# Attention and mixture-of-experts layer on one core: values masked on TensorE, window contexts on token rows, statistics of later tiles joined to those of x1

## The chip, the core and the metric

One core of one Trainium2 chip runs the whole layer in one launch. The metric is the device time of the launch in microseconds. All of it is fp32 but for a few products in fp32r and bf16. Engines are named as the profile names them: PE (TensorE), DVE (VectorE), ACT (ScalarE), POOL (GpSimd) and SP (SyncE, which only starts transfers here).

## What is computed

32 sequences of 256 tokens with 128 channels; 16 heads of 8 channels; windows of 32 tokens that begin every 128 tokens, after one global token at the front of each sequence; 8 experts, the best 2 of each token.

```python
q, k, v = (ln(x) @ Wq + bq), (ln(x) @ Wk + bk), (ln(x) @ Wv + bv)      # heads of 8
gctx = softmax(q[:, :1] k^T * scale) @ v                # the global token, over all 256 tokens
widx = arange(num_windows)[:, None] * 128 + arange(32)  # in the tokens behind the global one
ctx  = softmax(q[:, 1:][widx] k[:, 1:][widx]^T * scale) @ v[:, 1:][widx]
x1   = x + concat([gctx, scatter(ctx)]) @ Wo + bo
g    = ln(x1) @ gate                                    # 8 logits, top two, softmax of the two
out  = x1 + sum over the two experts of weight * (silu(ln(x1) @ w0) * (ln(x1) @ w1)) @ wo
```

## The kernel before

The 8192 tokens are 16 tiles of 512: two sequences, or four chunks of 128 token rows, each with one window. Two phases follow one another.

The first phase (the loop over `s`, 18 steps) is a software pipeline written out by hand, in each engine's own order. In step `s` tile `s` is transposed and projected, tile `s-1` goes through its softmaxes, contexts and output projection, and tile `s-2` through its second normalisation and the gate. Waits are semaphores, and an engine runs its instructions strictly as written. The order of PE in a step: window scores L841 and global scores L849, L851 of `s-1`, transposes of x L815 of `s`, transposes of x2 L911 of `s-2`, projections of queries and keys L822, L823 and of values L828 of `s`, gate logits L917 of `s-2`, transposes of the global probabilities L860 and the window contexts L869, L873 of `s-1`, the folded keys L836 of `s`, the global mix L881 and its projection L888 of `s-1`, for every second step the ranking of the tokens L928 to L937, and the output projection L897 to L901 of `s-1`.

Windows and heads are handled with masks. The four windows' queries are copied four times by ACT with a mask of the head's place in its group (`q_heads`, L418), the keys four times with a mask of the group (`k_groups`, L421). So one product of 128x128 per window has all 16 heads' scores: partitions are (place in group, query), columns (group, key). DVE's transpose of 32x32 blocks (L586) turns the exponentials into `wpT`, with (place in group, key) on the partitions and (window, group, query) along them.

Values: ACT writes the 32 window tokens four times side by side (`xT_win`, L408), PE multiplies these 128 columns by Wv (L828), and DVE masks the product by head (`spread_v`, L560) into `v_heads`. The context L869 then is a product of 32 value channels by 32 queries for each window and group, that leaves channels on partitions 32c; L873 sums the exponentials with `head_rows` as weights, so that each sum stands in all 8 channels of its head. DVE takes the reciprocal of 128x128 sums (L598) and multiplies it into `C` (L600). `C` is the stationary operand of the output projection.

Statistics: DVE works out mean and variance of tile `s+1` of x (`statistics1`, L532 to L543) after the global context and ahead of `add_attention` (L614), which waits for the output projection. Those of x1 (`statistics2`) stand right behind `add_attention`. POOL raises the variance to the power -0.5 (L280, L287); ACT normalises x (L398), DVE normalises x1 (`normalise2`, L553), which is what L911 transposes.

The second phase runs the experts over 140 blocks of 128 rows gathered in DRAM. It isn't touched by the change.

Of the kernel before, what the change touches and what calls it, by code (L numbers as in the profile page):

```python
# [5 lines left out]
def preln_attention_moe_kernel(  # L6
# [39 lines left out]
    QC = WIN + 1  # L46
    GR = 32
    ROUND = 12582912.0
# [29 lines left out]
    with ctx:  # L78
# [6 lines left out]
        def sem(name):  # L85
# [29 lines left out]
        xn1 = sb("xn1", [P, 2, NB, E])  # L115
        xT, xT_win = sb("xT", [P, 2, TOK]), sb("xT_win", [P, NB, 4, WIN])
# [3 lines left out]
        v_heads = sb("v_heads", [P, 2, NB, E])  # L120
# [8 lines left out]
        den_rec = sb("den_rec", [P, NB * WIN])  # L129
# [37 lines left out]
        w_hi_ready, w_lo_ready = sem("w_hi_ready"), sem("w_lo_ready")  # L167
        (stats1_ready, scale1_ready, xn1_ready, T1_done, xT_ready, QK_done, q_first_ready, qk_ready,
# [4 lines left out]
         CT_done, C_ready, mix_done, gmix_ready, Z_done, zctx_ready, O_done, x1_ready) = (  # L173
            sem(n) for n in ("S_done", "G_done", "ws_ready", "gshift_ready", "wp_ready", "pg_ready", "wpT_ready",
                             "diag_ready", "PGT_done", "pgT_ready", "CT_done", "C_ready", "mix_done", "gmix_ready",
# [24 lines left out]
        def batch_at(s):  # L200

            for m, tiles in enumerate(BATCHES):
                if tiles[-1] + 2 == s:
                    return m
            return None

# [7 lines left out]
        STEPS = NT + 2  # L214
# [59 lines left out]
        def _(pool):  # L274
# [66 lines left out]
            scale1(0)  # L341
# [13 lines left out]
            pool.drain()  # L355
            g.tensor_tensor(in_group[:], head_mask[:, 0:4], head_mask[:, 4:8], ALU.add)
# [3 lines left out]
            g.tensor_tensor(in_group[:], in_group[:], head_mask[:, 12:16], ALU.add)  # L360
            pool.drain()
# [3 lines left out]
            pending = []  # L365
            for s in range(STEPS):
                if has(s - 2):
                    scale2(s - 2)
                for _n in range(min(2, len(pending))):
                    scatter(*pending.pop(0))  # L370
                if has(s):
                    spread_q_first(s)
                for _n in range(min(2, len(pending))):
                    scatter(*pending.pop(0))
                if 4 <= s < 4 + NE:
                    rest_weights(s - 4)
                if has(s + 1):
                    scale1(s + 1)
                if s == 0:
                    later_constants()  # L380
                m = batch_at(s)
                if m is not None:
                    c0, n = chunks_of(m)
                    pending += [(m, c) for c in range(c0, c0 + n)]
            for m, c in pending:
                scatter(m, c)
# [4 lines left out]
        def _(act):  # L391
            s_ = nc.scalar

            def normalise1(t):
                act.wait_ge(scale1_ready, t + 1)
                need(act, mix_done, t - 1)
                for j in range(NB):
                    last = s_.activation(xn1[:, t % 2, j], XP[:, t * NB + j, X1:X1 + E], ACT.Identity,  # L398
                                         scale=rstd1[:, j:j + 1], bias=shift1[:, j:j + 1])
                last.then_inc(xn1_ready, 1)  # L400

            def keep_xT(t):
                act.wait_ge(T1_done, t + 1)
                need(act, G_done, t - 1)
                need(act, V_done, t)
                s_.activation(xT[:, t % 2], F[:, 0], ACT.Identity)
                win = F[:, 0].rearrange("p (j q) -> p j q", q=P)[:, :, 1:QC]
                s_.activation(xT_win[:], win.unsqueeze(2).broadcast_to([P, NB, 4, WIN]), ACT.Identity).then_inc(xT_ready, 1)  # L408

            def keep_qk(t):  # L410
                act.wait_ge(QK_done, t + 1)
                need(act, q_glob_ready, t)
                q = F[:, 0, 0:NB * QC].rearrange("p (j q) -> p j q", q=QC)
                k = F[:, 0, NB * QC:NB * QC + NB * WIN].rearrange("p (j q) -> p j q", q=WIN)
                s_.activation(q_first[:], q[:, 0:NB:2, 0], ACT.Identity, bias=Bq[:, 0:1]).then_inc(q_first_ready, 1)
                need(act, S_done, t)
# [7 lines left out]

            def keep_U(t):
# [4 lines left out]
            def exps(t):  # L430
                act.wait_ge(ws_ready, t + 1)
                need(act, wpT_ready, t)
                s_.activation(wp[:], ws[:], ACT.Exp, scale=SCALE).then_inc(wp_ready, 1)
                act.wait_ge(gshift_ready, t + 1)
                need(act, PGT_done, t)
                s_.activation(pg[:], F[0:NS * GR, 3, 0:SEQ], ACT.Exp, scale=SCALE, bias=gshift[:, 0:1],
                              accum_out=gsum[:, 0:1]).then_inc(pg_ready, 1)

# [47 lines left out]
            for s in range(STEPS):  # L486
                if has(s - 1):
                    exps(s - 1)
# [10 lines left out]
                if has(s):  # L499
                    keep_qk(s)  # L500
# [6 lines left out]
                if 3 <= s < 3 + NE:  # L507
                    split_weights(s - 3)
                m = batch_at(s)
# [4 lines left out]
                if m is not None:  # L514
                    keep_base(m)
            for r in range(2):
# [10 lines left out]
        def _(dve):  # L527
            v = nc.vector

            def statistics(t, stats, mv, var):  # L530
# [5 lines left out]
                dve.drain()  # L536
                return v.tensor_scalar(var[:], mv[:, :, 1], EPS, None, ALU.add)  # L537

            def statistics1(t):
                dve.wait_ge(x_in[t], 16)  # L540
                need(dve, scale1_ready, t)
                statistics(t, stats1, mv1, var1)
                v.tensor_scalar(minus_mean[:], mv1[:, :, 0], -1.0, None, ALU.mult).then_inc(stats1_ready, 1)  # L543
# [12 lines left out]

            def spread_v(t):
                dve.wait_ge(V_done, t + 1)
                need(dve, CT_done, t - 1)
                v.tensor_tensor(v_heads[:, t % 2].rearrange("p w (c r) -> p (w c) r", r=GR),  # L560
                                F[:, 1].rearrange("p (w r) -> p w r", r=GR),
                                head_rows[:].unsqueeze(1).broadcast_to([P, NB * HG, GR]), ALU.mult).then_inc(v_heads_ready, 1)
# [20 lines left out]
            def turn_probs(t):  # L583
                dve.wait_ge(wp_ready, t + 1)
                need(dve, CT_done, t)
                v.transpose(wpT[:], wp[:]).then_inc(wpT_ready, 1)  # L586
                dve.wait_ge(pg_ready, t + 1)
# [6 lines left out]
            def window_context(t):  # L594
                dve.wait_ge(CT_done, t + 1)
                need(dve, O_done, t)
                n = NB * WIN
                v.reciprocal(den_rec[:], F[:, 4, n:2 * n])  # L598
                dve.drain()
                v.tensor_tensor(C[:, :, 1:QC], F[:, 4, 0:n].rearrange("p (w q) -> p w q", q=WIN),  # L600
                                den_rec[:].rearrange("p (w q) -> p w q", q=WIN), ALU.mult).then_inc(C_ready, 1)

            def global_context(t):
                dve.wait_ge(Z_done, t + 1)
                n = NS * GR
# [154 lines left out]
            statistics1(0)  # L760
            dve.wait_ge(masks_ready, 1)
            for s in range(STEPS):
                m = batch_at(s)
# [5 lines left out]
                if has(s - 1):  # L769
                    turn_probs(s - 1)  # L770
                if has(s):
                    spread_v(s)
                if s == 0:
                    split_bias()
                if s == 1:
                    dve.wait_ge(pool_consts, 1)
                if has(s - 2):
# [3 lines left out]
                if has(s - 1):  # L781
                    window_context(s - 1)
                if m is not None:
# [3 lines left out]
                if has(s + 1):  # L787
                    statistics1(s + 1)
# [5 lines left out]
                if s == 1:  # L794
                    segments()
# [12 lines left out]
        def _(pe):  # L808
            mm = nc.tensor.matmul

            def turn_x1(t):
                pe.wait_ge(xn1_ready, t + 1)
                need(pe, qk_ready, t)
                for j in range(NB):
                    last = nc.tensor.transpose(F[:, 0, j * P:(j + 1) * P], xn1[:, t % 2, j], ident[:])  # L815
# [9 lines left out]
            def project_v(t):  # L825
                need(pe, U_ready, t)
                for w in range(NB):
                    last = mm(F[:, 1, w * E:(w + 1) * E], xT_win[:, w].rearrange("p g k -> p (g k)"), Wv[:], start=True, stop=True)  # L828
# [34 lines left out]
            def window_context(t):  # L863
# [3 lines left out]
                for w in range(NB):  # L867
                    for c in range(HG):
                        mm(F[32 * c:32 * (c + 1), 4, w * WIN:(w + 1) * WIN], v_heads[:, t % 2, w, 32 * c:32 * (c + 1)],  # L869
                           wt[:, w, c], start=True, stop=True)  # L870
                n = NB * WIN
                for c in range(HG):
                    last = mm(F[32 * c:32 * (c + 1), 4, n:2 * n], head_rows[:], wt[:, :, c], start=True, stop=True)  # L873
                last.then_inc(CT_done, 1)

            def mix_global(t):
                pe.wait_ge(pgT_ready, t + 1)
                need(pe, x1_ready, t)
                for b in range(NS):
                    for c in range(SEQ // P):  # L880
                        last = mm(F[:, 5, b * GR:(b + 1) * GR], xn1[:, t % 2, b * 2 + c], pgT[:, c, b * GR:(b + 1) * GR],  # L881
# [109 lines left out]
            turn_x1(0)  # L991
# [3 lines left out]
            for s in range(STEPS):  # L995
# [3 lines left out]
                if has(s) and s > 0:  # L999
# [13 lines left out]
                if has(s - 1):  # L1013
                    mix_global(s - 1)
                    project_mix(s - 1)
                m = batch_at(s)
# [44 lines left out]
```

## Time and profile before

| | us |
|---|---|
| median of three runs (576.65 to 578.66) | 578.06 |
| the profiled execution, its own time | 576.51 |
| its span, first to last instruction | 574.8 |

Busy times of the engines in that span: PE 483.6 us (84%), PE's weight loads 389.3, DVE 322.4 (56%), ACT 256.9 (45%), POOL 255.9 (45%). The page's slices show two stretches: the first phase, to about 325 us, with few transfers and a granted clock of PE between 0.5 and 0.9, and the second, with a clock of 0.9 or more and transfers throughout.

Such a profile is read by stage. The engines run one step's work side by side, so what matters is which wait of the engine that sets the pace ends last. A clock of 0.5 in the rows means 1.2 GHz, 1.0 means 2.4 GHz. An fp32 product is recorded as two instructions, so x8 on a line are four products. A group's time reaches from the start of its first instruction to the end of its last; as matmuls are pipelined, the next group's start is the better measure of how long PE was held.

### The profile page before, as it was taken

Reading aid. Unit: us, or ns where it says so; the run is one execution under the profiler, and the core shown is the slowest. Engines: PE = TensorE matmul, PEld = TensorE weight load, DVE = VectorE, ACT = ScalarE, POOL = GpSimd, SP = SyncE. Lnnn points to the kernel's source line nnn. Section 1 sums busy time; section 2 is a strip of 40 time slices with the busy share of each in tenths; the row PEclk is TensorE's granted clock in tenths of the full one; section 3 lists DMA queues with packets and bytes.
Section 4 is the critical chain, followed back from the end, with each engine's and each line's share of the span. In section 5 each row is a group of like instructions: output and inputs, shape, how many; then the busy total and the mean of one; then the engine's idle time right before and its main releaser. Section 6 shows DMA issues by size and latency. Waiting matters only on the chain.

```text
span 574.8 us, 12118 instructions
## 1 busy us (share of the span) xinstructions
PE 483.6 (84%) x3319; PEld 389.3 (68%) x3319; DVE 322.4 (56%) x1368; ACT 256.9 (45%) x802; POOL 255.9 (45%) x313
## 2 busy tenths in 40 slices
PE   3769898988888798898875299989999499999994
PEld 2647765767676586676654178778888288888883
DVE  1574566677667656566654445545555155555552
ACT  4524444455654435525410055545555155555552
POOL 3211044355453433423333526655666346665665
PEclk9965665686766757657655579999999799999999
DMA  7840001011110001001110246776553334444440
GB/s 199 212 139 2 1 20 39 20 39 38 38 38 21 22 36 38 30 10 38 38 39 28 87 130 180 217 216 189 168 177 109 96 99 134 127 131 126 117 124 17
DMA packets 43712, 50.69 MB, mean 88 GB/s; under 512 B 7018, under 2 KB 37998, under 8 KB 43646
## 3 DMA queue, kind: packets, MB, share of 16 engines
q1 hardware_dynamic: 34974, 28.65, 19.0%
q0 software_dynamic: 8672, 21.25, 10.4%
q8 instruction: 29, 0.48, 0.3%
q14 instruction: 37, 0.30, 0.2%
HBM read 26.25 MB, written 24.82 MB: 89 GB/s over the span
## 4 chain that ended last, share of the span: by engine, by line
issue 37%; PE 34%; POOL 15%; SPq 4%; POOLq 3%; DMA 3%; DVE 2%; ACT 1%; DVEq 0%
POOL low_rows L297 9%; PE F L986 8%; PE F L971 6%; PE F L973 5%; PE F L972 5%; PE F L978 4%; POOLq L281 3%; PE F L956 2%; POOL W L302 2%; SPq L242 2%; POOL rstd L287 1%; SPq L238 1%; SPq L243 1%; DMA high_rows<-xg 1%; POOL high_rows L308 1%
## 5 line engine op out<-in xcount | busy, mean ns | idle before, releaser
L746 DVE TENSOR_TENSOR hid<-sil,F 128x256 f32<-128x256 f32 x140 | 59.0, 422 | 96.9 <-ACT sil L473 96.9
L473 ACT ACTIVATE sil<-F 128x256 f32<-128x256 f32 x140 | 53.6, 383 | 102.1 <-PE F L973 102.1
L308 POOL DMA_INDIRECT high_rows<-xg x70 | 68.1, 972 | 56.8 <-DVE xg L757 29.5
L986 PE MATMUL F<-W,hT 128*128 x560 | 89.2, 282 | 3.0 <-ACT hT L483 1.7
L308 POOL DMA_INDIRECT out_dram<-xg x70 | 67.9, 970 | 51.8 <-issue 30.2
L986 PEld LDWEIGHTS F<-W,hT 128*128 128x128 f32 x560 | 73.4, 191 | 5.8 <-issue 4.4
L297 POOL DMA_INDIRECT low_rows<-XP,dst x64 | 63.9, 999 | 19.6 <-issue 19.6
L971 PE MATMUL F<-W,x_hi 128*128 x140 | 69.2, 495 | 1.4 <-DVE x_lo L750 1.3
L973 PE MATMUL F<-W,x_lo 128*128 x140 | 56.4, 403 | 0.0
L972 PE MATMUL F<-W,x_hi 128*128 x140 | 56.2, 402 | 0.0
L483 ACT ACTIVATE hT<-F 128x256 f32<-128x256 f32 x140 | 54.8, 392 | 2.5 <-PE F L978 2.5
L398 ACT ACTIVATE xn<-XP,shift,rstd 128x128 f32<-128x128 f32 x64 | 26.4, 482 | 66.1 <-POOL shift L282 66.1
L978 PE MATMUL F<-ident,hid 128*128 128x128 f32 x280 | 53.4, 272 | 0.0
L280 POOL TENSOR_TENSOR rstd<-var,half_power 128x4 f32<-128x4 f32 x16 | 16.5, 1033 | 79.4 <-DVE minus_mean L543 79.4
L956 PE MATMUL F<-ident,xg 128*128 128x128 f32 x140 | 39.7, 284 | 14.1 <-DMA xg<-low_rows 8.0
L757 DVE SCALAR_TENSOR_TENSOR xg<-F,xg 128x128 f32<-128x128 f32 x140 | 48.1, 343 | 6.2 <-PE F L986 6.0
L478 ACT ACTIVATE x_hi<-F 128x128 fp32r<-128x128 f32 x140 | 38.1, 272 | 22.2 <-PE F L956 22.0
L750 DVE TENSOR_TENSOR x_lo<-F,x_hi 128x128 fp32r<-128x128 f32 x140 | 39.8, 284 | 14.4 <-ACT x_hi L478 14.3
L287 POOL TENSOR_TENSOR rstd<-var,half_power 128x4 f32<-128x4 f32 x16 | 16.2, 1011 | 61.6 <-DVE var L537 61.6
L911 PE MATMUL F<-ident,XP 128*128 128x128 f32 x64 | 15.1, 379 | 33.4 <-DVE XP L553 33.4
L978 PEld LDWEIGHTS F<-ident,hid 128*128 128x128 f32 x280 | 35.0, 140 | 12.0 <-issue 0.2
L911 PEld LDWEIGHTS F<-ident,XP 128*128 128x128 f32 x64 | 9.7, 189 | 39.3 <-DVE XP L553 39.3
(205 smaller groups left out, 946.9 us busy)
## 6 DMA issues: line engine op xcount, KB each, us to landing
xg<-low_rows SPq DMA_DIRECT2D x70, 130.0 KB, 2.5
xg<-high_rows SPq DMA_DIRECT2D x70, 130.0 KB, 2.0
XP<-_attn_hidden_states_dram SPq DMA_DIRECT2D x16, 256.0 KB, 5.1
W_in<-in_L_ffn_w_kernel_dram SPq DMA_DIRECT2D x2, 1024.0 KB, 8.8
low_rows<-pad_rows SPq DMA_DIRECT2D x9, 130.0 KB, 1.9
high_rows<-pad_rows SPq DMA_DIRECT2D x9, 130.0 KB, 2.4
high_rows<-xg POOLq DMA_INDIRECT x70, 2.8
out_dram<-xg POOLq DMA_INDIRECT x70, 2.3
```

The lines of the kernel that those rows point to most:

```text
L297: g.indirect_dma_start(rows[0], bass.IndirectOffsetOnAxis(ap=dst[:, c:c + 1], axis=0), XP[:, c], None, bounds_check=NROWS - 1, oob_is_err= ...
L308: g.indirect_dma_start(to, bass.IndirectOffsetOnAxis(ap=xg[:, q, col:col + 1].bitcast(u32), axis=0), src, None, bounds_check=last, oob_is_ ...
L473: s_.activation(sil[:, b % NUP], UP[:, b % NUP, 0:H], ACT.Silu).then_inc(sil_ready, 1)
L483: s_.activation(hT[:, b % 2], HT[:, b % 2, 0:H], ACT.Copy).then_inc(hT_ready, 1)
L746: v.tensor_tensor(hid[:, b % NUP], sil[:, b % NUP], UP[:, b % NUP, H:2 * H], ALU.mult).then_inc(hid_ready, 1)
L757: v.scalar_tensor_tensor(xg[:, q, X1:ROW], Y[:, 0:E], xg[:, q, col:col + 1], xg[:, q, X1:ROW], ALU.mult, ALU.add).then_inc(y_ready, 1)
L956: nc.tensor.transpose(XT[:, b % 2, 0:P], xg[:, q, XN:XN + E], ident[:]).then_inc(XT_done, 1)
L971: mm(UP[:, b % NUP], x_hi[:, b % NUP], hi, start=True, stop=False)
L972: mm(UP[:, b % NUP], x_hi[:, b % NUP], lo, start=False, stop=False)
L973: mm(UP[:, b % NUP], x_lo[:, b % NUP], hi, start=False, stop=True).then_inc(UP_done, 1)
L978: last = nc.tensor.transpose(HT[:, b % 2, c * P:(c + 1) * P], hid[:, b % NUP, c * P:(c + 1) * P], ident[:])
L986: last = mm(Y[:, 0:E], hT[:, b % 2, c * P:(c + 1) * P], w2_[:, bass.ds(expert * (HC * E) + c * E, E)], start=(c == 0), stop=(c == HC - 1))
```

## The change

Six edits, all in the first phase.

1. The copy `xT_win` and DVE's `spread_v` are gone. `Wv_heads` holds Wv four times, each with the columns of one place in the groups and zeros elsewhere. PE multiplies, per window, the 32 window tokens by each of the four, into partitions 32i. A new `keep_v` on ACT copies the 128x512 result into `v_heads`, ahead of `keep_qk`.
2. `v_heads` has four further columns per group, set once by POOL, with the sums' mask. The window context is turned round: `wpT` is the stationary operand and `v_heads` with its 36 columns the moving one, into partitions 32w. Queries are on the rows, sums in columns 32 to 35. The products L873 are gone.
3. DVE takes the reciprocal of 128x16 sums and multiplies into `ctx_rows`; PE transposes this once (`turn_context`, behind `mix_global`), and ACT copies it into `C` (`keep_context`, behind `keep_mix`).
4. The statistics of x run three tiles ahead: tiles 0 to 2 before the loop, tile `t+3` inside `statistics2(t)`.
5. `xn1` has three buffers. `scale1` on POOL stands behind `spread_q_first`; the scatters of four chunks follow it. The splitting of the experts' weights comes three steps later.
6. `segments` moves from the end of step 1 to ahead of the window context, `later_constants` from step 0 to step 1, `scale1(0)` behind the masks, the first transposes behind those of Wk.

```diff
             def keep_xT(t):
-                need(act, V_done, t)
-                s_.activation(xT[:, t % 2], F[:, 0], ACT.Identity)
-                win = F[:, 0].rearrange("p (j q) -> p j q", q=P)[:, :, 1:QC]
-                s_.activation(xT_win[:], win.unsqueeze(2).broadcast_to([P, NB, 4, WIN]), ACT.Identity).then_inc(xT_ready, 1)
+                need(act, V_done, t - 1)
+                s_.activation(xT[:, t % 2], F[:, 0], ACT.Identity).then_inc(xT_ready, 1)
...
+            def keep_v(t):
+                act.wait_ge(V_done, t + 1)
+                need(act, CT_done, t - 1)
...
+                s_.activation(v_heads[:, t % 2, :, :, 0:4 * D].rearrange("p w c r -> p (w c) r"),
+                              F[:, 1].rearrange("p (w r) -> p w r", r=4 * D), ACT.Identity).then_inc(v_heads_ready, 1)
...
+            def keep_context(t):
+                act.wait_ge(TR_done, t + 1)
+                need(act, O_done, t)
...
+                s_.activation(C[:, :, 1:QC], F[:, 4, CT:CT + NB * WIN].rearrange("p (w q) -> p w q", q=WIN),
+                              ACT.Identity).then_inc(C_ready, 1)
...
@@ ACT, step s @@
                 if has(s):
+                    keep_q_first(s)
+                    keep_v(s)
                     keep_qk(s)
...
                 if has(s - 1):
                     keep_mix(s - 1)
+                    keep_context(s - 1)
...
@@ DVE @@
             def statistics2(t):
+                u = t + AHEAD1
+                if has(u):
+                    dve.wait_ge(x_in[u], 16)
+                    spread(u, stats1)
+                dve.drain()
+                spread(t, stats2)
+                dve.drain()
+                gather(stats2, mv2)
+                if has(u):
+                    gather(stats1, mv1)
                 need(dve, scale2_ready, t)
                 dve.drain()
-                statistics(t, stats2, mv2, var2).then_inc(stats2_ready, 1)
+                v.tensor_scalar(var2[:], mv2[:, :, 1], EPS, None, ALU.add).then_inc(stats2_ready, 1)
+                if has(u):
+                    leave1(u)
...
             def window_context(t):
                 dve.wait_ge(CT_done, t + 1)
-                need(dve, O_done, t)
-                n = NB * WIN
-                v.reciprocal(den_rec[:], F[:, 4, n:2 * n])
-                dve.drain()
-                v.tensor_tensor(C[:, :, 1:QC], F[:, 4, 0:n].rearrange("p (w q) -> p w q", q=WIN),
-                                den_rec[:].rearrange("p (w q) -> p w q", q=WIN), ALU.mult).then_inc(C_ready, 1)
+                need(dve, TR_done, t)
+                ctx_v = F[:, 4, 0:HG * VC].rearrange("p (c r) -> p c r", r=VC)
+                v.reciprocal(ctx_rec[:], ctx_v[:, :, 4 * D:VC])
+                dve.drain()
+                v.tensor_tensor(ctx_rows[:].rearrange("p (c g d) -> p c g d", c=HG, d=D),
+                                ctx_v[:, :, 0:4 * D].rearrange("p c (g d) -> p c g d", d=D),
+                                ctx_rec[:].unsqueeze(3).broadcast_to([P, HG, 4, D]), ALU.mult).then_inc(rows_ready, 1)
...
@@ DVE, step s @@
-                if has(s):
-                    spread_v(s)
...
-                if has(s + 1):
-                    statistics1(s + 1)
...
@@ PE @@
             def project_v(t):
...
                 for w in range(NB):
-                    last = mm(F[:, 1, w * E:(w + 1) * E], xT_win[:, w].rearrange("p g k -> p (g k)"), Wv[:], start=True, stop=True)
+                    keys = xT[:, t % 2, w * P + 1:w * P + QC]
+                    for i in range(4):
+                        last = mm(F[WIN * i:WIN * (i + 1), 1, w * E:(w + 1) * E], keys, Wv_heads[:, i], start=True, stop=True)
...
             def window_context(t):
...
                 for w in range(NB):
                     for c in range(HG):
-                        mm(F[32 * c:32 * (c + 1), 4, w * WIN:(w + 1) * WIN], v_heads[:, t % 2, w, 32 * c:32 * (c + 1)],
-                           wt[:, w, c], start=True, stop=True)
-                n = NB * WIN
-                for c in range(HG):
-                    last = mm(F[32 * c:32 * (c + 1), 4, n:2 * n], head_rows[:], wt[:, :, c], start=True, stop=True)
+                        last = mm(F[WIN * w:WIN * (w + 1), 4, c * VC:(c + 1) * VC], wt[:, w, c], v_heads[:, t % 2, w, c],
+                                  start=True, stop=True)
...
+            def turn_context(t):
+                pe.wait_ge(rows_ready, t + 1)
+                nc.tensor.transpose(F[:, 4, CT:CT + E], ctx_rows[:], ident[:]).then_inc(TR_done, 1)
...
                 if has(s - 1):
                     mix_global(s - 1)
+                    turn_context(s - 1)
                     project_mix(s - 1)
```

## Rows read from the trace of the kernel before

**Rows 1.** Busy time by stretch; columns: stretch, length, engines' busy us, clock, DMA share, GB/s.

```profile
50.00:340.00 290.00, 236.08 (x1742) 181.69 (x1743) 178.18 (x852) 119.77 (x333) 109.19 (x126) 0.63 0.11 36
```

**Rows 2.** Waits of PE from 60 to 310 us: total, times, longest.

```profile
PE F L911 <- DVE XP L553: 24.1, 14, 2.7
```

**Rows 3.** PE's timeline, a step at the high clock: start, us, engine, line, [idle before].

```profile
222.62 0.66 PE L911 MATMUL F<-ident,XP 128*128 128x128 f32 x4 [1.33 <-DVE XP L553]
...
226.06 0.46 PE L869 MATMUL F<-wpT,v_heads 128*32 128x32 f32 x32
...
226.71 0.43 PE L836 MATMUL F<-q_glob,WkT 128*128 128x64 f32 x2
227.17 1.14 PE L881 MATMUL F<-pgT,xn 128*128 128x32 f32 x8
...
230.02 0.58 PE L897 MATMUL F<-bias,ones_b 3*128 3x512 bf16 x1 [0.70 <-DVE C L609]
```

**Rows 4.** PE's timeline, a step at the low clock.

```profile
201.55 1.12 PE L911 MATMUL F<-ident,XP 128*128 128x128 f32 x4 [2.54 <-DVE XP L553]
...
203.33 1.92 PE L828 MATMUL F<-Wv,xT_win 128*128 128x128 f32 x8
205.03 1.72 PE L917 MATMUL F<-G,x2T 128*128 128x8 f32 x8
...
207.72 0.65 PE L869 MATMUL F<-wpT,v_heads 128*32 128x32 f32 x32
...
208.73 0.69 PE L836 MATMUL F<-q_glob,WkT 128*128 128x64 f32 x2
209.21 1.86 PE L881 MATMUL F<-pgT,xn 128*128 128x32 f32 x8
```

**Rows 5.** PE's timeline, a step whose clock rises midway.

```profile
98.67 1.12 PE L911 MATMUL F<-ident,XP 128*128 128x128 f32 x4 [1.34 <-DVE XP L553]
...
104.36 1.11 PE L881 MATMUL F<-pgT,xn 128*128 128x32 f32 x8
```

**Rows 6.** PE's timeline, a low step without ranking, mix to output projection.

```profile
49.36 1.86 PE L881 MATMUL F<-pgT,xn 128*128 128x32 f32 x8
...
52.93 0.58 PE L897 MATMUL F<-bias,ones_b 3*128 3x512 bf16 x1 [0.70 <-DVE C L609]
```

**Rows 7.** DVE's timeline, from the output projection's end to what L911 waits for.

```profile
216.97 0.69 DVE L614 TENSOR_TENSOR XP<-XP,F 128x512 f32<-128x512 f32 x1 [1.77 <-PE F L901]
217.75 0.87 DVE L532 BATCH_NORM_STATS2 stats<-XP 128x6 f32<-128x128 f32 x4
218.69 0.38 DVE L535 BATCH_NORM_AGGREGATE mv<-stats 128x2 f32<-128x6 f32 x4
...
219.25 0.69 DVE L568 TENSOR_REDUCE wmax<-F 128x16 f32<-128x512 f32 x1
...
221.47 1.10 DVE L553 TENSOR_SCALAR XP<-XP,mv,rstd 128x128 f32<-128x128 f32 x4
...
224.79 0.69 DVE L560 TENSOR_TENSOR v_heads<-F,head_rows 128x512 f32<-128x512 f32 x1 [1.24 <-PE F L828]
```

**Rows 8.** ACT's timeline in the same step.

```profile
222.04 0.58 ACT L406 ACTIVATE xT<-F 128x512 f32<-128x512 f32 x1
222.51 0.58 ACT L408 ACTIVATE xT_win<-F 128x512 f32<-128x512 f32 x1
...
224.06 1.50 ACT L418 ACTIVATE q_heads<-F,bq_group,in_group 128x128 f32<-128x128 f32 x4
225.43 1.52 ACT L421 ACTIVATE k_groups<-F,bk_group,group_rows 128x128 f32<-128x128 f32 x4
226.80 0.32 ACT L442 ACTIVATE pgT<-F 128x128 f32<-128x128 f32 x1
```

**Rows 9.** DVE's timeline, first and last instruction of the segment constants.

```profile
35.43 0.20 DVE L664 CAST count_f<-count_i 128x96 f32<-128x96 int32 x1
...
38.22 0.22 DVE L694 TENSOR_SCALAR before<-before,same_role 32x16 f32<-32x16 f32 x1
```

More of the change, by code:

```diff
@@ L46, in preln_attention_moe_kernel @@
     QC = WIN + 1
+    VC = 4 * D + 4
     GR = 32
+    CT = 256
     ROUND = 12582912.0
@@ L198, in tile_rows, with batch_ending, batch_with @@
             return XP[:, t * NB:(t + 1) * NB, c:c + n]
-        def batch_at(s):
+        def batch_ending(t):
             for m, tiles in enumerate(BATCHES):
-                if tiles[-1] + 2 == s:
+                if tiles[-1] == t:
                     return m
             return None
+        def batch_with(t):
+            return next(m for m, tiles in enumerate(BATCHES) if t in tiles)
         def chunks_of(m):
@@ L355, in _ @@
             pool.drain()
+            for b in range(2):
+                last = g.tensor_copy(v_heads[:, b, :, :, 4 * D:VC].rearrange("p w c r -> p (w c) r"),
+                                     head_rows[:, 0:GR:D].unsqueeze(1).broadcast_to([P, NB * HG, 4]))
+            last.then_inc(v_consts, 1)
             g.tensor_tensor(in_group[:], head_mask[:, 0:4], head_mask[:, 4:8], ALU.add)
@@ L364, in _ @@
             g.tensor_tensor(bk_group[:], group_rows[:], Bk[:].broadcast_to([P, HG]), ALU.mult).then_inc(masks_ready, 1)
-            pending = []
-            for s in range(STEPS):
+            scale1(1)
+            for s in range(NT + LAST):
                 if has(s - 2):
                     scale2(s - 2)
-                for _n in range(min(2, len(pending))):
-                    scatter(*pending.pop(0))
                 if has(s):
                     spread_q_first(s)
[L373 to L376, printed above, removed]
-                if has(s + 1):
+                if has(s + 1) and s > 0:
                     scale1(s + 1)
-                if s == 0:
+                if s == 1:
                     later_constants()
[L381 to L386, printed above, removed]
+                if has(s - 4):
+                    for c in range((s - 4) * NB, (s - 3) * NB):
+                        scatter(batch_with(s - 4), c)
+                if 7 <= s < 7 + NE:
+                    rest_weights(s - 7)
             for b in range(NBLK):
@@ L485, in _ @@
             normalise1(0)
-            for s in range(STEPS):
+            for s in range(NT + LAST):
                 if has(s - 1):
-                    exps(s - 1)
+                    exp_windows(s - 1)
+                    exp_global(s - 1)
                 if has(s):
@@ L758, in keep_y @@
                                        ALU.mult, ALU.add).then_inc(y_ready, 1)
[L760 to L763, printed above, removed]
+            v.memset(Wv_heads[:], 0.0)
+            for t in range(AHEAD1):
+                statistics1(t)
+                if t == 0:
+                    dve.wait_ge(small_in, 9 * 16)
+                    for i in range(4):
+                        last = v.tensor_copy(Wv_heads[:, i].rearrange("p (c g d) -> p c g d", c=HG, d=D)[:, :, i],
+                                             Wv[:].rearrange("p (c g d) -> p c g d", c=HG, d=D)[:, :, i])
+                    last.then_inc(wv_ready, 1)
+            split_bias()
+            for s in range(NT + LAST):
                 if has(s - 1):
@@ L814, in turn_x1 @@
                 for j in range(NB):
-                    last = nc.tensor.transpose(F[:, 0, j * P:(j + 1) * P], xn1[:, t % 2, j], ident[:])
+                    last = nc.tensor.transpose(F[:, 0, j * P:(j + 1) * P], xn1[:, t % 3, j], ident[:])
                 last.then_inc(T1_done, 1)
@@ L994, in _ @@
             mm(F[0:1, 6, 0:E], Bv[:], Wo[:], start=True, stop=True).then_inc(bias_done, 1)
-            for s in range(STEPS):
+            for s in range(NT + LAST):
                 if has(s - 1):
@@ L998, in _ @@
                     score_global(s - 1)
-                if has(s) and s > 0:
+                if has(s):
                     turn_x1(s)
```

89 lines of the change are left out of this document (50 added, 39 removed).

## The prediction

> **What bounds the kernel now.** I read the busy times by stretch first. From 50 to 340 us PE is busy for 236.08 of 290 us, more than any other engine, at a mean granted clock of 0.63 [rows 1]. The change touches this phase alone: in the second phase no instruction moves, and I carry its time over unchanged. Next come PE's waits. One stands out: ahead of L911, the transposes of x2, PE waits for `normalise2` on DVE, 24.1 us in 14 steps, 2.7 at most [rows 2]. So a step is one closed loop. PE runs without a break from L911 to the end of the transposes of x; beside its last part DVE goes from the output projection's end through `add_attention`, the statistics of x1, two score reductions and `normalise2`, and PE waits for that. Both arcs are on the path. The reader should see that ahead of L911 it isn't PE that ends last, and that everywhere else nearly always it is.
>
> The clock decides how long PE's arc is. From L911 to the global mix L881 it is 4.55 us where the clock is high (222.62 to 227.17) [rows 3], 7.66 where it is low (201.55 to 209.21) [rows 4], and 5.69 where it rises midway (98.67 to 104.36) [rows 5]. Of the 14 steps with a full set of work, six are like the first (4.55 or 4.56), four like the second (7.66), four like the third (5.69 to 6.11). The wait ahead of L911 sorts them: all the low ones follow a wait of 2.5 us or more, as the 2.54 of rows 4; the ten others follow 1.33 to 1.64, as in rows 3 and 5.
>
> **Part 1: the statistics of x go onto the loop's DVE arc.** Before, they stood ahead of `add_attention`, and DVE still waited 1.77 us there for PE (row of L614) [rows 7]: they were free. Now the four BATCH_NORM instructions of tile t+3 run between `add_attention` and those of x1. Four take 0.87 us from start to end, 0.79 counted as spacing, plus 0.09 for one more drain. Four more aggregates follow (0.38 from start to end, 0.29 as spacing) ahead of the variance, and two small operations stand ahead of the window scores; between the end of the aggregates and L568 there is 0.18 for a drain and one such operation [rows 7], so I give the two 0.16. Sum 0.79 + 0.09 + 0.29 + 0.16 = 1.33 us per step. DVE has no idle time from L614 to L553, so nothing covers it. PE's answer is a longer wait, which hides nothing either, as its next work needs x2. It happens for tiles 3 to 15, 13 times: **17.3 us**. POOL's power comes 1.2 us later too, but DVE's score work still covers it. What becomes earlier (x normalised sooner by ACT) removes a wait that PE hardly has.
>
> **Part 2: the values' copy delays ACT.** At the high clock ACT is already exactly as late as PE: its copy of the global probabilities starts at 226.80, and PE's mix, which needs it, at 227.17 [rows 3, 8]. The eight masked copies ahead of it take 224.06 to 226.80, 2.74 us. Now `keep_v` stands ahead of them and waits for the values' product; DVE's `spread_v`, which waited for the same, started at 224.79, 2.17 us after L911 [rows 7]. A copy of 128x512 holds ACT for 0.47 to 0.58 us (xT and xT_win) [rows 8]. So: 2.17 + 0.55 + 2.74 + 0.32 = 5.8 us after L911 for the mix, instead of 4.55: **+1.25 us**. The removed `xT_win` gives nothing back: it ended at 223.09, when PE was still in its own transposes. Who is queued behind: all of ACT's step, and behind `pgT` PE's mix, its projection and the output projection.
>
> At the low clock the values' product is issued by 205.03, 3.48 us after L911 [rows 4], and ends some 0.2 later: ACT would be ready at about 3.7 + 0.55 + 2.74 + 0.3 = 7.3 us, and PE itself sets the mix.
>
> **Part 3: PE's own work.** Values: 16 products of 32 columns instead of four of 128, four side by side, so the streamed columns are as many; I add 0.2 us for the switch to narrow products and back, with 0 to 0.5 as ends. Context: before, 16 + 4 narrow products held PE for 0.65 us (226.06 to 226.71) or, low, 1.01 (207.72 to 208.73) [rows 3, 4]; neighbours had different column groups (32c). Now the output's place is 32w and the inner loop runs over c, so four neighbours use one column group and I expect them one behind the other. Low clock: four full products of the values hold PE for 1.70 us (203.33 to 205.03), 0.213 per instruction of 128 columns [rows 4]; 36 columns make 0.060, and 32 instructions 1.92 us. With a drain, 2.1 instead of 1.01: **+1.1 us**, at the high clock +0.5. Upper end: weights (32 of 128 columns of a load; the mix holds PE for some 0.21 per instruction with 128 loaded [rows 4], so 0.053) not hidden behind streaming, 32 x 0.113 = 3.6 us, +2.8. Lower end: all four column groups busy, 0.5 us, -0.4. I take the middle one, since the mix's 0.21 is all load, with its 32 streamed columns hidden. The one transpose and ACT's copy of the context run beside the mix's own copy, its projection and the mask, 1.5 us: nothing, at most 0.3. The shorter reciprocal (128x16) is off the path, as PE waits for the global context.
>
> The Trainium skill bears on the order of these products (TensorEngine Tiling (Array Packing), Key Properties): different tiles can load and multiply in parallel, and changing the tiling mode drains the engine. By this, neighbours on one tile share no time, and the values' product pays a drain that full products don't.
>
> Low steps therefore go from 7.66 to 7.66 + 0.2 + 1.1 = 8.96 us to the mix; PE's sum at the high clock (3.44 + 0.2 + 1.15 + 0.46 = 5.25) stays under ACT's 5.8.
>
> **Part 4: the clock.** With 1.33 us more, a wait ahead of L911 is never under 2.66. Every step that had 2.5 or more ran this stretch at the low clock. I expect the six high steps to be lost, and some to rise midway: four did so out of ten; of fourteen I take five. The Trainium skill says the same of the gate in general (TensorE: Matmul & The Clock Gate, What's actually happening): throttled is the default, and activity releases it.
>
> All low: six steps 6 x (8.96 - 4.55) = 26.5; four mixed 4 x 8.96 - 23.5 = 12.3; four low 5.2; the last context 1.1: 45.1 us. From mix to output projection a low step takes 3.57 us (49.36 to 52.93) [rows 6], a high one 2.85 [rows 3]: ten times 0.72, 7.2. With part 1: 69.6. Five steps that rise midway get 8.96 - 7.3 + 0.7 = 2.4 back each: -12. **Sum +57.6 us.** Start: `segments`, 3.0 us on the path (35.43 to 38.44) [rows 9], moves ahead of the first context, where it has to wait for constants that come later; I book zero, -3 to +3. Its own time 576.5 + 57.6 = 634.1; the median is 1.5 above the profiled run: 635.7, **636 us**.
>
> **The rivals.**
> - *Clock as now.* The same delays, but the high steps stay high, since what counts may be PE's dense work ahead of the wait and not the wait: 17.3 + 14 x 1.25 + 1.1 = 35.9, so 614 (602 to 624). For it: ten of 14 steps reach the high clock now.
> - *Context wholly serial.* Loads not hidden: 1.7 us more in some 14 steps, 24 us: 660. For it: nothing; against it: the mix, whose stream hides.
> - *Context side by side after all.* Then low steps are ACT's, 7.5 us: nine steps by 1.45, some 623. It lies in the range.
> - *Faster.* PE's arc shrinks and alone sets the step: the context saves 0.4, the ranking steps start 0.8 sooner by the shorter reciprocal, the queries 0.5 without `xT_win`: 15 x 0.8 = 12 us, 566. It decides only if DVE has 1.33 us to spare ahead of L553 and ACT 1.25 ahead of `pgT`. The 24.1 us wait and the 0.37 us between `pgT` and the mix speak against it.
> - *No change.* The delays are covered by work I read wrongly: 578.
>
> **How the numbers follow.** Forecast (622 to 652) 0.55; clock as now 0.28; wholly serial 0.10; faster 0.05; no change 0.02. Range 600 to 656: it holds the first two and the side-by-side context and leaves out the serial one and both below. This kernel's measurements tell 0.3% (1.7 us) from no change. Slower 0.93, same 0.02, faster 0.05.
>
> **What would show it.** Part 1: eight BATCH_NORM in a row behind L614 and a wait ahead of the x2 transposes of 2.6 us or more, total over 35 us. Part 2: at a high clock PE waits about 1 us for `pgT` ahead of the mix. Part 3: the context products 2.1 us at the low clock. Part 4: a mean clock of about 0.55 in the first phase, and steps of 22 to 24 us. I am wrong if the products on one column group run side by side, if the clock holds, or if DVE's path behind L614 isn't what L911 waits for.

## The result, and the profile after

| | before | after |
|---|---|---|
| median, us | 577.36 (4 runs) | 624.75 (4 runs, 617.94 to 631.48) |
| profiled execution / its span | 576.51 / 574.8 | 617.94 / 616.2 |
| ratio | | 1.0705 (1.0658 to 1.0752) |

Slower by 7%. The four executions after fall in two pairs, 618 us at a mean granted clock of 0.77 and 631 at 0.73; the ratio here and in the experiments is that of each kernel's executions within 1.5% of its fastest, and the profile is of the faster pair.

The first phase of the changed kernel by busy times, the stretch of [rows 1]:

```profile
50.00:340.00 290.00, 236.31 (x1887) 179.89 (x1883) 145.35 (x743) 116.13 (x331) 94.60 (x111) 0.64 0.07 25
```

The clock is hardly another, 0.64 against 0.63, and PE is as busy; it gets less done, as the phase now ends 40 us later. The waits of PE in the changed kernel, 60 to 350 us, against [rows 2]:

```profile
PE F L964 <- DVE XP L602: 37.0, 14, 3.5
PE F L934 <- ACT pgT L468: 9.9, 12, 0.9
PE F L950 <- DVE C L655: 4.2, 6, 0.7
```

The wait ahead of the x2 transposes (now L964) grew from 24.1 to 37.0 us, and a new one stands ahead of the global mix (L934): 9.9 us in 12 steps, 0.9 in most, for ACT's copy of the global probabilities.

PE's timeline in a step of the changed kernel, the counterpart of [rows 3 to 5]:

```profile
211.82 1.12 PE L964 MATMUL F<-ident,XP 128*128 128x128 f32 x4 [2.92 <-DVE XP L602]
...
213.73 1.74 PE L880 MATMUL F<-Wv_heads,xT 128*32 128x128 f32 x32
215.40 1.06 PE L970 MATMUL F<-G,x2T 128*128 128x8 f32 x8
...
216.97 0.92 PE L921 MATMUL F<-v_heads,wpT 128*32 128x36 f32 x32
217.82 0.43 PE L888 MATMUL F<-q_glob,WkT 128*128 128x64 f32 x2
219.16 1.91 PE L934 MATMUL F<-pgT,xn 128*128 128x32 f32 x8 [0.90 <-ACT pgT L468]
```

It begins at the low clock, which rises within the values' product and is low again in the mix, and takes 7.34 us to the mix. Of the 14 full steps twelve have the values' product at the low clock, all or most of it, and the context at the high one (7.01 to 7.53 us to the mix); in two of them, which start at 108.80 and 149.69, the x2 transposes ran at the high clock and it fell before that product. Two steps are low throughout, 8.5 us, and none is high throughout. One of the two:

```profile
86.95 1.11 PE L964 MATMUL F<-ident,XP 128*128 128x128 f32 x4 [3.47 <-DVE XP L602]
...
88.86 1.94 PE L880 MATMUL F<-Wv_heads,xT 128*32 128x128 f32 x32
90.73 1.88 PE L970 MATMUL F<-G,x2T 128*128 128x8 f32 x8
...
93.58 1.47 PE L921 MATMUL F<-v_heads,wpT 128*32 128x36 f32 x32
94.97 0.69 PE L888 MATMUL F<-q_glob,WkT 128*128 128x64 f32 x2
95.45 1.86 PE L934 MATMUL F<-pgT,xn 128*128 128x32 f32 x8
```

ACT in the step of 211.82:

```profile
215.55 0.60 ACT L438 ACTIVATE v_heads<-F 128x512 f32<-128x512 f32 x1 [1.45 <-PE F L880]
216.04 1.50 ACT L420 ACTIVATE q_heads<-F,bq_group,in_group 128x128 f32<-128x128 f32 x4
217.41 1.53 ACT L423 ACTIVATE k_groups<-F,bk_group,group_rows 128x128 f32<-128x128 f32 x4
218.78 0.33 ACT L468 ACTIVATE pgT<-F 128x128 f32<-128x128 f32 x1
```

The copy waits 1.45 us for the values' product, the eight masked copies follow, and `pgT` starts 6.96 us behind L964; at the high clock of [rows 3, 8] it was 4.18 behind L911. DVE from the residual sum to the second normalisation, against [rows 7]:

```profile
205.03 0.69 DVE L660 TENSOR_TENSOR XP<-XP,F 128x512 f32<-128x512 f32 x1 [1.20 <-PE F L954]
205.63 1.81 DVE L562 BATCH_NORM_STATS2 stats<-XP 128x6 f32<-128x128 f32 x8
207.51 0.64 DVE L566 BATCH_NORM_AGGREGATE mv<-stats 128x2 f32<-128x6 f32 x8
...
208.46 0.68 DVE L610 TENSOR_REDUCE wmax<-F 128x16 f32<-128x512 f32 x1
...
210.66 1.10 DVE L602 TENSOR_SCALAR XP<-XP,mv,rstd 128x128 f32<-128x128 f32 x4
```

Eight statistics instead of four, eight aggregates instead of four: from the sum to L610 3.43 us, before 2.28.

Where the time is, from the starts of the groups in both timelines, summed over all steps (us):

| part of a step | before | after | |
|---|---|---|---|
| start to the first x2 transposes | 41.7 | 42.8 | +1.1 |
| x2 transposes to mix | 87.1 | 110.2 | +23.1 |
| mix to output projection | 56.6 | 56.5 | -0.1 |
| output projection to residual sum | 43.0 | 44.9 | +1.9 |
| residual sum to x2 transposes (14) | 79.5 | 93.1 | +13.6 |

Together 39.7 of the 41.4 us between the spans; the second phase, at a mean clock of 0.93 before and 0.92 after, takes 1.7 more.

### The profile page after: what moved, and what is told of

It reads as the page before. It is cut to its first block, busy times and chain, and to the rows that moved or that the text cites. A ratio compares the mean times of both kernels' runs of the same rounds, so it can differ in the third digit from the quotient of the medians.

```text
span 616.2 us, 12671 instructions
## 1 busy us (share of the span) xinstructions
PE 504.0 (82%) x3591; PEld 400.0 (65%) x3591; DVE 304.3 (49%) x1357; ACT 260.1 (42%) x818; POOL 255.9 (42%) x315
## 4 chain that ended last, share of the span: by engine, by line
PE 50%; issue 15%; DVE 10%; ACT 7%; POOL 5%; DVEq 5%; SPq 4%; DMA 3%; POOLq 1%; ACTq 0%
PE F L1039 8%; PE F L1024 5%; PE F L952 4%; PE F L1025 4%; PE F L1026 4%; PE F L880 4%; PE F L1031 4%; PE F L934 3%; DVE stats L562 3%; ACT k_groups L423 3%; POOL low_rows L306 2%; ACT q_heads L420 2%; PE F L964 2%; PE F L1009 2%; DVEq L620 2%
## 5 line engine op out<-in xcount | busy, mean ns | idle before, releaser
L296 POOL TENSOR_TENSOR rstd<-var,half_power 128x4 f32<-128x4 f32 x16 | 16.5, 1033 | 136.3 <-DVE var L595 136.3
L964 PE MATMUL F<-ident,XP 128*128 128x128 f32 x64 | 17.0, 416 | 45.5 <-DVE XP L602 45.5
L449 ACT ACTIVATE wp<-ws 128x512 f32<-128x512 f32 x16 | 10.1, 629 | 99.0 <-DVE ws L612 99.0
L504 ACT ACTIVATE x_hi<-F 128x128 fp32r<-128x128 f32 x140 | 38.2, 273 | 23.1 <-PE F L1009 22.7
L796 DVE TENSOR_TENSOR x_lo<-F,x_hi 128x128 fp32r<-128x128 f32 x140 | 39.8, 284 | 14.8 <-ACT x_hi L504 14.6
L964 PEld LDWEIGHTS F<-ident,XP 128*128 128x128 f32 x64 | 10.9, 208 | 51.0 <-DVE XP L602 51.0
L1009 PEld LDWEIGHTS F<-ident,xg 128*128 128x128 f32 x140 | 20.2, 144 | 26.8 <-DMA xg<-low_rows 8.6
```

Of the source, the lines that this page charges most:

```text
L1009: nc.tensor.transpose(XT[:, b % 2, 0:P], xg[:, q, XN:XN + E], ident[:]).then_inc(XT_done, 1)
```

## The experiments

Three theories stood: DVE's arc (its chain from the residual sum to the second normalisation) is bare, the copy delays ACT, and what the clock grants follows PE's idle time. Each ratio is to the kernel before, run on the same chip (medians of 580.2 us for the first four experiments, 577.15 for the next four, 576.49 for the last). Two experiments that ran on different chips are best compared by their ratios.

**Statistics of x back ahead of the residual sum.**

```diff
@@ statistics2 @@
-                if has(u):
-                    dve.wait_ge(x_in[u], 16)
-                    spread(u, stats1)
...
@@ DVE, step s @@
                     global_context(s - 1)
+                if has(s - 1) and has(s - 1 + AHEAD1):
+                    statistics1(s - 1 + AHEAD1)
```

> The changed kernel, with the statistics of x (still three tiles ahead) taken out of the second statistics and put back ahead of the residual sum, where DVE waits 1.2 to 3.1 us for PE. Theory (they lie bare on DVE's arc): from the residual sum to the next x2 transposes 5.65 us instead of 6.79, 13 times 1.14 = 14.8 us less, and no new wait of DVE: 603 beside 618 of the changed kernel. If a shorter wait ahead of the x2 transposes also gives the high clock back, further steps drop to the 5.8 us that ACT needs: down to 590. Rival (ACT's copy and the clock alone cost the time, the arc has slack): 616 to 618.

604.31 us, ratio 1.0346 (1.0239 to 1.0453), against 1.0705 for the change. The arc is 5.65 us, as before, in all steps but one (5.93). But the waits ahead of the x2 transposes are 1.33 to 1.88 us now, and still only two steps of the profiled execution (607.56 us) have the high clock from these transposes to the mix. So a short wait alone doesn't hold it. These two steps are as ACT allows, 5.79 and 5.80 us to the mix:

```profile
141.79 0.66 PE L958 MATMUL F<-ident,XP 128*128 128x128 f32 x4 [1.77 <-DVE XP L594]
...
147.59 1.08 PE L928 MATMUL F<-pgT,xn 128*128 128x32 f32 x8 [0.89 <-ACT pgT L468]
```

Of the other twelve, five begin high and fall by the start of the values' product, without a wait in between:

```profile
100.95 0.66 PE L958 MATMUL F<-ident,XP 128*128 128x128 f32 x4 [1.80 <-DVE XP L594]
...
102.01 1.94 PE L874 MATMUL F<-Wv_heads,xT 128*32 128x128 f32 x32
```

**The values' copy on DVE.**

```diff
@@ ACT, step s @@
-                    keep_v(s)
@@ DVE, step s @@
                     turn_global_probs(s - 1)
+                if has(s):
+                    spread_v(s)
@@ spread_v(t) waits for V_done and CT_done, then copies F[:, 1] into v_heads with v.tensor_copy @@
```

> The changed kernel, with the copy of the values moved from ACT to DVE, at the place where the masking by DVE stood before. Theory (the copy delays ACT's eight masked copies and so the global probabilities): PE's wait of 0.9 us ahead of the global mix, 9.9 us in 12 steps, goes, and the time falls by 8 to 12 us, to 606 to 610 beside 618. Rival (PE's longer context and values' products set the mix, so the wait only moves): at most 3 us less.

620.90 us, 1.0665 (1.0538 to 1.0793). The wait for `pgT` is gone in all steps, and a step whose clock rises midway reaches the mix after 6.30 us:

```profile
231.70 0.92 PE L973 MATMUL F<-ident,XP 128*128 128x128 f32 x4 [2.74 <-DVE XP L601]
...
238.00 1.14 PE L943 MATMUL F<-pgT,xn 128*128 128x32 f32 x8
```

Yet no gain in time can be told from the change (1.0658 to 1.0752), where 8 to 12 us were expected: only five steps are of this kind, three take 7.7 to 7.8 us and six, low throughout, 8.51, so that the stretches to the mix sum to 111.9 us instead of 110.2. The wait was real; in the profiled execution the clock took the gain. By time alone this is what the rival said, and the expectation was missed.

**The context's loops exchanged.**

```diff
-                for w in range(NB):
-                    for c in range(HG):
+                for c in range(HG):
+                    for w in range(NB):
```

> The changed kernel, with the two loops of the window context exchanged, so that four neighbouring products go to four different column groups. Theory (products on one column group follow one another): the 32 instructions hold PE for 0.4 to 0.5 us at the high clock and 0.6 to 0.7 at the low, instead of 0.85 and 1.39. In time it gives next to nothing here, as PE waits 0.9 us for ACT right behind them: 0 to 2 us less. Rival (column groups make no difference, the instructions have a floor of their own): 0.85 and 1.39 stay.

624.68 us, 1.0783 (1.0702 to 1.0865): no gain, as expected. The products and what follows them, at the high and (lower pair) at the low clock:

```profile
92.33 0.47 PE L921 MATMUL F<-v_heads,wpT 128*32 128x36 f32 x32
92.73 0.43 PE L888 MATMUL F<-q_glob,WkT 128*128 128x64 f32 x2
```

```profile
71.71 0.71 PE L921 MATMUL F<-v_heads,wpT 128*32 128x36 f32 x32
72.34 0.69 PE L888 MATMUL F<-q_glob,WkT 128*128 128x64 f32 x2
```

0.40 and 0.63 us instead of 0.85 and 1.39, for 16 products in 32 instructions. Order matters, by a factor of 2.1 to 2.2. The Trainium skill (TensorE: Matmul & The Clock Gate, Wait — 56ns, not 53.3ns?) states that starts never lie closer than about 25 ns, however few columns are streamed. Where the neighbours share a column group, 0.85 / 32 = 27 ns agrees; with four groups in turn, 0.40 / 32 = 12.5 ns is below it, and the measurement decides.

**The joined statistics alone, on the kernel before.**

```diff
-                if has(s + 1):
-                    statistics1(s + 1)
@@ statistics2(t): bn_stats and bn_aggr of tile t + 3 beside those of x1, as in the change @@
```

> The kernel before with one part alone: statistics of x three tiles ahead and joined to those of x1; values and contexts as before. Theory of the bare arc: from the residual sum to the x2 transposes 6.8 instead of 5.65 us, 13 times: +15 us, 592 beside 577, if the clock stays. Theory with the clock (waits of 2.5 us and more cost the high clock in the stretch behind them): in addition the six steps that reach the mix in 4.6 us take 6 to 7.7, +9 to +18: 601 to 610. Rival (covered): 577.

607.69 us beside 580.2. But the four executions differ: one took 593.88 us, 14 more than the kernel before, as much as the arc alone would give, and three took 606.97 to 611.34. The trace is of the one of 611.34. In it the arc is 6.8 us as expected (14 arcs sum to 93.8 instead of 79.5), and the stretches to the mix go from 87.1 to 100.8 us with values and contexts untouched: no step is high throughout any more, the shortest takes 5.97 us, and four take 7.66. Its stretch from 60 to 300 us has a clock of 0.59, that of the kernel before 0.64:

```profile
60.00:300.00 240.00, 200.55 (x1400) 158.67 (x1400) 134.95 (x645) 103.10 (x284) 84.52 (x99) 0.59 0.07 26
```

So 1.14 us of DVE work per step costs its own length. In the traced execution it costs as much again through PE's clock; that the longer arc brings this on is argued and not shown, as one execution in four took only 14 us more.

**All three edits together.** The edits of the first three experiments on the changed kernel.

> The changed kernel with all three edits: statistics of x ahead of the residual sum, the values' copy on DVE, the context's loops exchanged. Theory (these three are all that the change lost, the rest is neutral): DVE's arc 5.65 us, no wait for the global probabilities, 4.45 us to the mix at the high clock and 7.7 at the low (the narrow values' products hold PE 1.86 us there instead of 1.70): about the kernel before, 572 to 584. Rival (row contexts and narrow values' products bring a cost of their own): over 590.

573.91 us, 0.9953 (0.9906 to 1.0000): no measurable difference from the kernel before, and by the ratios 7% less than the change. So these three account for the loss: whatever else the change costs or gives leaves nothing that this can tell.

**Filling products on PE, on the kernel before.** They take part in no result.

```diff
                 if has(s - 2):
+                    for _n in range(3):
+                        mm(F[:, 4, 384:384 + P], Wq[:], Wo[:], start=True, stop=True)
                     turn_x2(s - 2)
```

> The kernel before, with three fp32 products of 128x128 (of two weight matrices, into unused columns, never read) on PE between the transposes of x and those of x2, where PE otherwise waits 1.3 to 2.7 us for DVE. They hold PE for 1.3 us at the low clock, 0.7 at the high. Theory of the clock (idle PE ahead of the x2 transposes costs the high clock in the stretch behind): fewer steps take 7.66 us to the mix, some of the 5.7 to 6.1 go to 4.6; 555 to 570 beside 577. Rival (the clock depends on what PE does elsewhere, not on this wait): no gain, up to 4 us more for products that end late: 577 to 582.

557.49 us, 0.9628 (0.9555 to 0.9700). Work that nobody uses makes the kernel 20 us faster. Thirteen of 14 steps reach the mix after 4.55 to 4.57 us:

```profile
194.55 0.83 PE L1003 MATMUL F<-Wo,Wq 128*128 128x128 f32 x6
197.17 0.66 PE L911 MATMUL F<-ident,XP 128*128 128x128 f32 x4 [1.79 <-DVE XP L553]
...
201.73 1.08 PE L881 MATMUL F<-pgT,xn 128*128 128x32 f32 x8
```

```profile
60.00:300.00 240.00, 207.94 (x1732) 160.23 (x1731) 162.68 (x769) 111.44 (x312) 96.06 (x112) 0.73 0.09 30
```

**Six of them in the changed kernel.**

> The changed kernel with six such products at the same place, 2.6 us at the low clock, where it waits 2.5 to 3.5 us. Theory of the clock: the stretch to the mix goes from 7.2 us to the 5.8 that ACT needs at the high clock, in most steps: 14 x 1.4 = 20 us less, 598 to 605 beside 618. Rival: 618 to 625.

592.18 us, 1.0265 (1.0178 to 1.0352), 26 us less than the faster pair of the change. To the mix 5.74 to 5.81 us in 13 of 14 steps, with the 0.9 us wait for `pgT`: ACT's sum of the prediction. This is the change with the high clock in that stretch, and beside the kernel before with filling products (557.49) it is 35 us slower. In the two profiled executions DVE's arcs are 14.1 us longer and the stretches to the mix 13.9.

The same comparison without filling products is 41 us. So the clock's share in the loss is some 6 us, which is no more than the intervals of the ratios leave open (about 5 us on either side); the two delays are the rest.

**Three of them with all edits.**

> The kernel with all three edits, with three such products. If both theories hold, the fastest of all: 550 to 568. If only the edits count: as the one without the products, 572 to 584.

548.53 us, 0.9516 (0.9428 to 0.9604): 29 us under the kernel before, and no version is measurably faster. PE's timeline of one step:

```profile
199.25 0.83 PE L1058 MATMUL F<-Wo,Wq 128*128 128x128 f32 x6
201.81 0.66 PE L967 MATMUL F<-ident,XP 128*128 128x128 f32 x4 [1.72 <-DVE XP L593]
...
205.43 0.47 PE L924 MATMUL F<-v_heads,wpT 128*32 128x36 f32 x32
205.83 0.43 PE L891 MATMUL F<-q_glob,WkT 128*128 128x64 f32 x2
206.27 1.08 PE L937 MATMUL F<-pgT,xn 128*128 128x32 f32 x8
```

All 14 full steps take 4.46 to 4.51 us to the mix. Beside the kernel before with the same filling products this is 9 us less by the medians and 1.1% by the ratios, whose intervals overlap. The 0.1 us per step to the mix is little of it; which part of the change gives the rest wasn't tested.

**One part at a time, at that clock.** Three more kernels: the statistics put back, with three filling products, as PE's wait is shorter there; the copy on DVE, with six; both, with three. The first is compared with a kernel that has six, so the number of filling products differs too.

> The changed kernel with the statistics of x put back ahead of the residual sum, and three filling products on PE ahead of the x2 transposes, so that the clock is alike in all steps. Beside the changed kernel with six such products (592): DVE's arc 5.65 instead of 6.79 us, 5.80 to the mix as there; 13 x 1.14 = 14.8 less, 575 to 580. Rival (part of the arc's length is hidden once the clock is high): 583 or more.

575.45 us, 1.0003 (0.9960 to 1.0045): 16.7 less than 592.18, or 15 by the ratios. The expected 14.8 of the arc is all of it that can be told.

> The changed kernel with the values' copy on DVE and six filling products. Beside the changed kernel with six (592): the 0.90 us wait for the global probabilities goes in all 14 steps, to the mix 4.9 instead of 5.8 us: 12.6 less, 577 to 582. Rival (as in the run without filling products, the gain vanishes): 588 to 592.

580.22 us, 1.0053 (1.0007 to 1.0098): 12.0 less, and 12 by the ratios. Here the gain that the clock had hidden is visible, 4.74 or 4.75 us to the mix in eleven steps.

> Both of these edits and three filling products; only the loops of the context differ from the fastest kernel so far (548.5). The context's 32 products on one column group each time hold PE 0.85 instead of 0.40 us, and nothing covers them now: 4.9 to the mix instead of 4.47, 14 x 0.45 = 6.3 more: 553 to 557. Rival (covered): 549.

553.28 us, 0.9566 (0.9520 to 0.9612): 4.8 more than with the loops exchanged by the medians, 3 by the ratios, whose intervals overlap. The time alone doesn't show a cost. The trace shows one, but smaller than expected: most steps reach the mix after 4.74 us instead of 4.46. Of the 0.45 us that the products hold PE longer, 0.28 remain, as the mix starts 0.27 us behind the folded keys here and 0.44 with the loops exchanged:

```profile
60.41 0.43 PE L891 MATMUL F<-q_glob,WkT 128*128 128x64 f32 x2
60.68 1.03 PE L937 MATMUL F<-pgT,xn 128*128 128x32 f32 x8
```

**More filling.** The version with all edits, five products.

> The fastest kernel so far with five filling products instead of three: 1.07 us at the high clock, 2.1 at the low, where PE waits 0.7 to 1.7 us behind the first three. If PE's remaining idle time there still costs clock: 540 to 548. If the clock is as high as it gets and the products begin to end late: 549 to 555.

550.04 us, 0.9509 (0.9469 to 0.9550): no further gain that can be told. In three steps PE goes from the filling products to the transposes without any wait, as it did with three products.

## Why the prediction was right, and where its sizes were off

The forecast was 636 us, slower, within 600 to 656; 624.75 was measured. The profiled execution was forecast at 634.1 and took 617.9, so 16 us of the 57.6 were too many. There is luck in the median: it lies between the two pairs of executions. The faster pair, 618, lies outside the band of the forecast itself (622 to 652) and inside that of the rival "clock as now" (602 to 624). No trace of the slower pair, 631, is kept, so which steps ran low in it isn't known.

- *Part 1, the bare arc:* right in mechanism and place. 1.33 us per step were forecast, 1.14 measured (6.79 against 5.65): the statistics and aggregates cost what their rows said, but with the drain behind the residual sum gone the first of them starts 0.60 us after the sum's start instead of 0.78. Putting them back gave 15 to 17 us with the clock held, 20 otherwise.
- *Part 2, the copy ahead of `pgT`:* right. 5.8 us to the mix at the high clock were forecast, 5.74 to 5.81 was measured wherever the clock was high (but for a few steps with filling products and no wait ahead of the x2 transposes, up to 6.05). Where the clock rises midway 7.3 were forecast, 7.0 to 7.5 measured. Moving the copy gave 12.0 us with the clock held and nothing measurable without.
- *Part 3, PE's own work:* that the order of column groups costs time is shown by the exchanged loops. The size was too high: 2.1 us forecast at the low clock, 1.39 measured; at the high clock 0.85 instead of 1.15. The sum 1.92 took every instruction at the full length of its stream, one behind the other; 1.39 / 32 = 43 ns is less than the 60 of that rule, so they are not wholly serial, and how they overlap is open. The values' product was 1.87 us against a forecast of 1.70 + 0.2. A low step took 8.51 us instead of 8.96. The transpose and ACT's copy of the context lay beside other work, as said: mix to output projection is unchanged.
- *Part 4, the clock:* this is the step that failed in size. All six high steps were lost, as forecast. But "every step that had 2.5 or more ran this stretch at the low clock" did not carry over: of fourteen steps with waits of 1.34 to 3.57 us twelve rise midway, where five were forecast. The signs set for it did not come either: the mean clock was 0.64 and not about 0.55, and steps took 19 to 22 us instead of 22 to 24. The sums: to the mix 36.8 us more were forecast and 23.1 measured, and seven steps at 8.96 - 7.3 = 1.7 us are 11.6 of the difference. Mix to output projection was to take 3.7 more and took as long as before; the arcs were to take 17.3 more and took 13.6. Against these 21 us too many stand 4.7 that were booked at nothing: 1.1 at the start, 1.9 from the output projection to the residual sum, 1.7 in the second phase.
- *The clock's price:* the forecast put 57.6 - 35.9 = 21.7 us on the clock. With filling products in both kernels the change costs 35 us, without them 41 (the faster pair), so it was some 6, at the edge of what these runs can tell.
- *The start* was booked at zero and cost 1.1 us, its share of part 1 included.
- *The rival "clock as now"* (614) named the same delays without the clock. With the clock held these came to 35 us beside its 35.9, though part 1 was smaller than its 17.3. Its condition did not hold, as no step stays high, but in time it was nearer than the forecast. The gain that the side-by-side context would give was put within the range, and none could be measured as long as ACT's wait stands behind it.

What stays open: what in PE's activity brings the high clock. Idle time ahead of the x2 transposes is a cause, since filling it alone raises the clock from 0.64 to 0.73 in the stretch from 60 to 300 us. It isn't the whole cause: with waits under 1.9 us (the first experiment) twelve of 14 steps had the values' product at the low clock all the same.

## What to carry to other kernels

Where two engines hand a step back and forth, find for each added instruction the wait that it stands behind: the four statistics were free on one side of the residual sum's wait and cost 1.14 us on the other, and a copy of 0.5 us ahead of eight that the critical engine needs cost 1.25 at the high clock, since it waits for PE itself. A longer wait of PE can change its clock too, so treat a measured gain or loss as the sum of delay and clock until a run with filling products holds the clock; here the clock was the smaller part. Neighbouring narrow products should write to different column groups.

## What the runs showed of the hardware

- Useless matmuls in PE's idle time made this kernel 3.7% faster, and the repaired one 4.4% (573.91 to 548.53). The Trainium skill (TensorE: Matmul & The Clock Gate, What's actually happening) puts it as throttled by default, released by activity; the trace agrees in so far as these products raised the mean clock from 0.64 to 0.73.
- A PE that the profile shows as busy is not thereby at the high clock: in the step of [rows 4] it works from L911 at 201.55 on with no wait over 0.31 us and is still at 1.2 GHz in the transposes of x, 18.6 us later. Those of x2, at 222.62 behind a wait of 1.33 us, run at 2.4 GHz [rows 3].

```profile
220.17 1.12 PE L815 MATMUL F<-ident,xn 128*128 128x128 f32 x4
```

- 16 fp32 products with 32 columns of weights and 36 streamed columns (32 instructions) hold PE at 2.4 GHz for 0.85 us where neighbours write to the same column group, and for 0.40 where four groups take turns.
